# Mean-free rows for the first layer norm, and its squares summed on ScalarE

## The chip, the cores and the metric

The kernel runs on one core of a Trainium2 chip. The metric is the device time of one execution in microseconds (us). The core's engines run beside each other, each with its own queue that it works through in order: TensorE (PE, matmuls into the eight PSUM banks), VectorE (DVE), ScalarE (ACT), GpSimd (POOL) and SyncE (SP, which issues DMAs). They are kept in step by semaphores: an instruction adds to one when it ends, and a later one waits for a count.

## What is computed

8192 tokens of width 128 (32 sequences of 256) go through a gated linear attention, a layer norm, a feed-forward layer of eight experts of which each token uses two, and a second layer norm. Cut to what matters:

```
x = L0_attn_inputs
x = layernorm(x + attention(x))      # o normed per head, times a gate, @ Wo
logits = x @ gate_w.T                # top 2 of 8 experts, softmax weights
x = layernorm(x + experts(x))

def layernorm(x, eps=1e-05):
    m = mean(x); v = var(x)          # along the 128 features
    return (x - m) / sqrt(v + eps)
```

The change is about the first layer norm and the choice of the two experts.

## The kernel before

The program has three stages, one after the other. Stage A is the attention, the first layer norm and the routing, in 16 units of 512 tokens (TL = 4 tiles of 128). Stage B runs the experts in 71 tiles of 256 rows. The last stage adds the two experts' results and does the second layer norm.

Stage A is a software pipeline. Each engine runs a `body(s, k)` per step: step s does the scan of unit s, the norms and the output projection of unit s-1, and the routing's end of unit s-2. Steps 4 to 11 are a hardware loop, the others are written out. The order in every body is written by hand, and an engine that waits holds back all that stands behind it in its body.

In a step VectorE does `log_sigmoid_d` (L825), `keys_values` (L841, four), four scans (L849), `head_sum` and `head_apply` of the unit before (L865, L873), `apply_gate` (L883), four `product`s (L859), and then, at the end of the step, `mask_sums` (L958), `layer_stats` (L891), `top_logits` (L918), `slots` (L976), `layer_aggr` (L899) and `top_experts` (L927, L928). `layer_shift` (L906) comes early in the next step, before the first scan.

PE does in step s: values 1 to 3 of unit s, `residual` (L678) of unit s-1, keys of unit s+1 (after the fourth `keys_values`), `positions`, `turn_o`, decays, values 0, queries, `project_o` (L686), gate inputs, and `heads` (L662), which waits for all four products of unit s. The projections all have line L622.

ScalarE does: `row_fields` (L529), `decay_exp` (L466, which waits for `log_sigmoid_d` and lets the first scan go), `square` (L489, waits for `heads`), `layer_apply` (L515), `head_root`, `copy_k` (L457, waits for the keys), `gates` between two table loads, `softplus_in`, `copy_q`, in steps 12 to 15 `split_lead` (L522), `softplus` (L449, L451), and last `layer_root` (L493, L495).

The rows of the first layer norm lie in PSUM: `residual` multiplies x by an identity and `project_o` adds go @ Wo on top, both with eight more columns for the expert logits (`idn_gw`, `wo_wogw`). Tiles 0 and 1 of a unit lie in bank 6, tiles 2 and 3 in bank 7; `wbank` is the 128 columns of a tile and `lbank` its 8 logits. VectorE reads mean and variance from them, ScalarE makes rstd (`lrs`) as exp(-0.5 ln(var + eps)), VectorE makes the shift -mean*rstd (`lsh`), and `layer_apply` writes rstd*x + shift to `yres`. POOL scatters the rows to the experts' regions in DRAM, eight indirect DMAs per unit, once `yres` and the `slots` of a unit are there.

Of the kernel before, what the change touches and what calls it, by code (L numbers as in the profile page):

```python
# [24 lines left out]
ALU = mybir.AluOpType  # L25
# [3 lines left out]
P = 128  # L29
# [85 lines left out]
def has(s, k, count):  # L115

    return s is None or 0 <= s - k < count
# [1 line left out]


DE = D + E
SETUP = {"ident": P, "gate_w": E, "Wg1": 16, "Wv": D, "bg": 1}
OTHERS = {"center": G * P, "tri": 2 * P, "numbers": 4 * E, "WoT": D, "Wo": D, "Wo_gate": E}


def build(nc, x, projections, setup, others, Wg2, w1, w2, out):
    with ExitStack() as ctx:  # L127
        def sb(name, shape, dt=F32):
            return ctx.enter_context(nc.sbuf_tensor(name, shape, dt))
# [7 lines left out]
        def sem(name):  # L137
            return ctx.enter_context(nc.semaphore(name))
# [23 lines left out]
        setup_c, (idn, gw, wg1, wv_c, bgc) = columns("setup_c", SETUP)  # L162
        others_c, (cen, tri_f, iota_e, wot, wo, wogw) = columns("others_c", OTHERS)
        idn_gw = setup_c[:, 0:DE]
        wo_wogw = others_c[:, sum(OTHERS.values()) - DE:]
        wv = wv_c.rearrange("p (g j h) -> p g j h", g=G, j=2)
        cen = cen.rearrange("p (g d) -> p g d", g=G)
        iota_e = iota_e.rearrange("p (n e) -> p n e", e=E)
# [28 lines left out]
        hrs = sb("hrs", [P, TL * H])  # L197
        on = sb("on", [P, 2, UNIT])
        go = sb("go", [P, UNIT])
        st6 = sb("st6", [P, TL, 6])  # L200
        mv = sb("mv", [P, TL, 2])
        lln = sb("lln", [P, TL])
        lrs = sb("lrs", [P, TL])
        lsh = sb("lsh", [P, TL])
        yres = sb("yres", [P, TT, ROW])
        diff = sb("diff", [P, TL])
        m8 = sb("m8", [P, TL, 8])
# [69 lines left out]
        lchain, lln_sb, lrs_sb, lsh_sb, y_sb = (  # L277
            sem(s) for s in ("lchain", "lln_sb", "lrs_sb", "lsh_sb", "y_sb"))
# [29 lines left out]
        def settle(eng):  # L308


            eng.sem_inc(pool_passed if eng is nc.gpsimd else dve_passed, 1)
# [121 lines left out]
        def _(act):  # L433
# [57 lines left out]
            def root(src, tmp, dst, bias, tmp_sb, dst_sb, n):  # L491

                nc.scalar.activation(tmp, src, ACT.Ln, bias=bias).then_inc(tmp_sb, 1)  # L493
                act.wait_ge(tmp_sb, n + 1)
                nc.scalar.activation(dst, tmp, ACT.Exp, scale=-0.5).then_inc(dst_sb, 1)  # L495

            def head_root(s, k):
                if has(k, 0, UNITS):
                    act.wait_ge(hss_sb, s.n + 1)
                    wait(act, on_sb, s.n)  # L500
                    root(hss[:], hln[:], hrs[:], eps[:, 1:2], hln_sb, hrs_sb, s.n)

            def layer_root(s, k):
                if has(k, 0, UNITS):
                    act.wait_ge(lchain, (s.n + 1) * 8)
                    wait(act, y_sb, s.n * TL)
                    root(mv[:, :, 1], lln[:], lrs[:], eps[:, 0:1], lln_sb, lrs_sb, s.n)

            def layer_apply(s, k):

                if not has(k, 0, UNITS):
                    return
                act.wait_ge(lsh_sb, s.n + 1)
                for t in range(TL):
                    nc.scalar.activation(yres[:, bass.ds(s.n * TL + t, 1), 0:D].rearrange("p a d -> p (a d)"),  # L515
                                         wbank[t], ACT.Identity, bias=lsh[:, t:t + 1], scale=lrs[:, t:t + 1]
                                         ).then_inc(y_sb, 1)

            def split_lead(e):
# [16 lines left out]
            def body(s, k):  # L536
                k1, k2, kn = (None,) * 3 if k is None else (k - 1, k - 2, k + 1)
                row_fields(s - 2, k2)
                decay_exp(s, k)
                square(s - 1, k1)  # L540
                layer_apply(s - 2, k2)
                head_root(s - 1, k1)
                copy_k(s + 1, kn)
                gates(s, k)
                softplus_in(s + 1, kn)
                copy_q(s + 1, kn)
                if k is not None and UNITS - E // 2 <= k < UNITS:
                    split_lead(2 * (k - UNITS + E // 2))
                softplus(s + 1, kn)
                layer_root(s - 1, k1)  # L550
            steps(act, *SA, body)

# [60 lines left out]
        def _(pe):  # L613
# [67 lines left out]
            def project_o(s, k):  # L681
                if not has(k, 0, UNITS):
                    return
                pe.wait_ge(go_sb, s.n + 1)
                for t in range(TL):
                    mm = nc.tensor.matmul(wrows[t], go[:, t * P:(t + 1) * P], wo_wogw,  # L686
                                          start=False, stop=(t % 2 == 1), skip_group_check=True)
                mm.then_inc(wo_ps, 1)

# [27 lines left out]
                stage(Step(0, 0, XB), 0)  # L717
            values(Step(0, 0, XB), 0, 0)
            pe.wait_ge(gw_sb, 1)
            nc.tensor.matmul(ps[:, 7, 0:E], wot, gw, start=True, stop=True).then_inc(wogw_ps, 1)  # L720
            pe.wait_ge(gw_sb, 2)

            def body(s, k):
# [82 lines left out]
        def _(dve):  # L806
# [75 lines left out]
                    wait(dve, wo_ps, s.n)  # L882
                    v.tensor_tensor(go[:], tbank, gate[:, s.par], ALU.mult).then_inc(go_sb, 1)  # L883

            def layer_stats(s, k):

                if not has(k, 0, UNITS):
                    return
                dve.wait_ge(wo_ps, s.n + 1)
                for t in range(TL):  # L890
                    v.bn_stats(st6[:, t, :], wbank[t]).then_inc(lchain, 1)  # L891

            def layer_aggr(s, k):
                if not has(k, 0, UNITS):
                    return
                dve.wait_ge(lchain, s.n * 8 + TL)
                settle(dve)
                for t in range(TL):
                    v.bn_aggr(mv[:, t, :], st6[:, t, :]).then_inc(lchain, 1)  # L899

            def layer_shift(s, k):

                if has(k, 0, UNITS):
                    dve.wait_ge(lrs_sb, s.n + 1)
                    wait(dve, y_sb, s.n * TL)
                    v.scalar_tensor_tensor(out=lsh[:], in0=mv[:, :, 0], scalar=-1.0, in1=lrs[:],  # L906
                                           op0=ALU.mult, op1=ALU.mult).then_inc(lsh_sb, 1)

            def top_logits(s, k):
                if not has(k, 0, UNITS):
                    return
                dve.wait_ge(wo_ps, s.n + 1)
                wait(dve, diff_sb, s.n)
                settle(dve)
                for t in range(TL):
                    v.max(m8[:, t, :], lbank[t]).then_inc(rchain, 1)  # L918

            def top_experts(s, k):  # L920
                if not has(k, 0, UNITS):
                    return
                dve.wait_ge(rchain, s.n * 9 + TL)
                wait(dve, ef_sb, s.n)
                settle(dve)
                for t in range(TL):
                    v.max_index(i8[:, t, :], m8[:, t, :], lbank[t]).then_inc(rchain, 1)  # L927
                v.tensor_tensor(diff[:], m8[:, :, 1], m8[:, :, 0], ALU.subtract).then_inc(diff_sb, 1)  # L928

            def one_hots(s, k):  # L930
                if not has(k, 0, UNITS):
# [56 lines left out]
                            ).then_inc(late_dve, 1)  # L988
            v.tensor_copy(yres[:, :, F_DEST], dest_i[:]).then_inc(dest_sb, 1)
            dve.wait_ge(wogw_ps, 1)  # L990
            v.tensor_copy(wogw, ps[:, 7, 0:E]).then_inc(gw_sb, 1)

            def body(s, k):
                k1, k2, kn = (None,) * 3 if k is None else (k - 1, k - 2, k + 1)
                log_sigmoid_d(s, k)
                one_hots(s - 2, k2)
                keys_values(s, k, 0)
                layer_shift(s - 2, k2)
# [24 lines left out]
                top_experts(s - 1, k1)  # L1023
            steps(dve, *SA, body)


# [182 lines left out]
```

## Time and profile before

| | |
|---|---|
| time, median of 3 runs (us) | 585.04 (584.5 to 587.25) |
| profiled execution: its time / its span (us) | 586.9 / 585.1 |
| busy: PE, VectorE, ScalarE, GpSimd (us) | 502.2, 426.6, 329.3, 305.1 |
| stage A | about 14 to 262 us of the span |
| stage B | about 286 to 560 us |
| mean granted TensorE clock | 0.946 |

A span runs from the first to the last instruction; 1.8 us of the time lie outside it. Line numbers (L891) are those of the kernel before. In a timeline each line begins with the start and the duration in us; consecutive instructions of one form are merged ("x4"), with the stretch from the first start to the last end as duration. Consecutive instructions of an engine overlap by some tens of ns, since the next one starts before the last has written its results. In brackets stands the idle time of the engine before the instruction, and what ended it.

### The profile page before, as it was taken

What the parts mean: (1) busy time and instruction counts of PE and PEld (TensorE: products, weight loads), DVE (VectorE), ACT (ScalarE), POOL (GpSimd) and SP (SyncE); (2) the same over time, 40 slices, a digit from 0 to 9 for tenths busy, and PEclk for the clock granted to TensorE, in tenths of its full rate; (3) what the DMA queues carried; (4) which work ended last, traced back from release to release, by engine and by line L of the source; (5) the groups of instructions that cost most, each with busy time, mean ns of one, the idle gap of its engine ahead of it and who ended that gap; (6) DMA issues with size and microseconds to landing.
All of it is one profiled execution on the core that took longest, in us unless ns stands there. A gap on an engine that the chain in (4) does not pass through costs nothing. (4 is left out here: it accounts for less than half of the span.)

```text
span 585.1 us, 13899 instructions
## 1 busy us (share of the span) xinstructions
PE 502.2 (86%) x3430; PEld 407.3 (70%) x3431; DVE 426.6 (73%) x1468; ACT 329.3 (56%) x746; POOL 305.1 (52%) x296
## 2 busy tenths in 40 slices
PE   5799999999999999640499999999999999994792
PEld 2366666666666666530399999999999999994330
DVE  1799999999999999962256666666666666660595
ACT  1566666666666777440155555555555555553287
POOL 0000766666666666657146666666666666664021
PEclk9999999999999999775599999999999999997798
DMA  8400211211111111013222222222222222221896
GB/s 287 142 20 18 56 56 58 58 57 55 55 55 55 55 38 43 32 45 117 64 60 79 73 75 83 70 77 71 82 74 73 77 79 77 72 64 31 301 339 193
DMA packets 41277, 49.93 MB, mean 85 GB/s; under 512 B 7039, under 2 KB 29828, under 8 KB 41248
## 3 DMA queue, kind: packets, MB, share of 16 engines
q1 hardware_dynamic: 32608, 32.60, 18.6%
q0 software_dynamic: 8640, 17.00, 9.1%
q8 instruction: 11, 0.18, 0.1%
q14 instruction: 18, 0.15, 0.1%
HBM read 27.19 MB, written 23.29 MB: 86 GB/s over the span
## 5 line engine op out<-in xcount | busy, mean ns | idle before, releaser
L405 POOL DMA_INDIRECT expert_rows<-yres,slot x128 | 144.1, 1126 | 135.9 <-ACT yres L529 56.0
L420 POOL DMA_INDIRECT expert_out<-yo,fdst x142 | 152.9, 1077 | 103.2 <-ACT yo L574 81.2
L777 PE MATMUL ps<-w2s,kv 128*128 x1136 | 138.0, 275 | 0.0
L777 PEld LDWEIGHTS ps<-w2s,kv 128*128 128x128 f32 x1136 | 132.9, 192 | 0.0
L622 PE MATMUL ps<-xs,wx 128*128 128x512 f32 x256 | 123.5, 607 | 3.1 <-DVE soft L825 1.7
L762 PE MATMUL ps<-xb,state_r 128*128 128x256 f32 x852 | 120.7, 292 | 0.0
L762 PEld LDWEIGHTS ps<-xb,state_r 128*128 128x128 f32 x852 | 107.5, 193 | 0.3 <-DVE xb L1082 0.3
L562 ACT ACTIVATE kv<-ps 128x512 f32<-128x512 f32 x142 | 85.0, 598 | 21.9 <-PE ps L762 6.6
L574 ACT ACTIVATE yo<-ps,fw 128x128 f32<-128x128 f32 x142 | 44.5, 365 | 89.8 <-PE ps L777 89.8
L662 PEld LDWEIGHTS ps<-others_c,state 128*128 128x128 f32 x512 | 60.6, 198 | 27.0 <-DVE state L859 27.0
L849 DVE TENSOR_TENSOR_SCAN state<-dec,kv 128x512 f32<-128x512 f32 x64 | 77.7, 1215 | 0.7 <-ACT dec L466 0.3
L662 PE MATMUL ps<-others_c,state 128*128 128x128 f32 x512 | 63.6, 284 | 14.3 <-DVE state L859 14.3
L1080 DVE CAST xb<-ps 128x256 fp32r<-128x256 f32 x71 | 30.2, 425 | 60.7 <-PE ps L618 60.7
L622 PEld LDWEIGHTS ps<-xs,wx 128*128 128x128 f32 x256 | 44.6, 193 | 40.5 <-issue 35.0
L1070 DVE CAST state_r<-w1hi 128x512 fp32r x71 | 30.7, 432 | 32.7 <-issue 17.2
L618 PE MATMUL ps<-setup_c,xl 128*128 128x128 f32 x142 | 27.9, 279 | 25.2 <-DMA xl<-expert_rows 25.2
L841 DVE TENSOR_TENSOR kv<-ps,ks 128x512 f32<-128x512 f32 x64 | 42.2, 680 | 0.1
L859 DVE TENSOR_TENSOR state<-qs,state 128x512 f32<-128x512 f32 x64 | 40.4, 671 | 0.0
L618 PEld LDWEIGHTS ps<-setup_c,xl 128*128 128x128 f32 x142 | 18.1, 145 | 25.7 <-issue 24.9
L457 ACT ACTIVATE ks<-ps 128x512 f32<-128x512 f32 x16 | 9.6, 597 | 44.1 <-PE ps L622 44.1
L1082 DVE TENSOR_TENSOR xb<-ps,xb 128x256 fp32r<-128x256 f32 x71 | 30.1, 424 | 2.4
L1071 DVE CAST state_r<-w1lo 128x512 fp32r x71 | 30.1, 423 | 0.0
(118 smaller groups left out, 575.5 us busy)
## 6 DMA issues: line engine op xcount, KB each, us to landing
xl<-expert_rows SPq DMA_DIRECT2D x71, 131.0 KB, 2.0
xs<-x SPq DMA_DIRECT2D x16, 256.0 KB, 2.7
state<-expert_out SPq DMA_DIRECT2D x16, 256.0 KB, 4.6
w1s<-expert_out SPq DMA_DIRECT2D x16, 256.0 KB, 5.1
out<-yres SPq DMA_DIRECT2D x16, 256.0 KB, 3.2
expert_out<-yo,fdst POOLq DMA_INDIRECT x142, 2.3
w1s<-w SPq DMA_DIRECT2D x1, 2048.0 KB, 10.4
w2s<-w SPq DMA_DIRECT2D x8, 256.0 KB, 6.0
```

What stands on the lines that cost most here:

```text
L405: pool.indirect_dma_start(out=rows, out_offset=bass.IndirectOffsetOnAxis(ap=slot[:, s % 2, m:m + 1], axis=0), in_=yres[:, s * TL + t, :], ...
L420: pool.indirect_dma_start(out=ybuf, out_offset=bass.IndirectOffsetOnAxis(ap=fdst[:, s.of(RB), t:t + 1], axis=0), in_=yo[:, s.of(RB), t, :] ...
L562: nc.scalar.activation(hb[:, s.par, 2 * b:2 * b + 2, :].rearrange("p f t -> p (f t)"), ps[:, 2 * s.par + b, :], ACT.Silu).then_inc(h_sb, 1)
L574: nc.scalar.activation(yo[:, s.of(RB), t, :], ps[:, 5 + s.par, t * D:(t + 1) * D], ACT.Copy, scale=fw[:, s.of(RB), t:t + 1]).then_inc(yo_s ...
L618: mm = nc.tensor.transpose(bank[:, t * P:(t + 1) * P], src(t), idn)
L622: nc.tensor.matmul(bank, wx[:, w, :], xs[:, s.of(XB)], start=True, stop=True).then_inc(done, 1)
L662: mm = nc.tensor.matmul(obank[:, t * P:(t + 1) * P], state[:, s.par, g, t * P:(t + 1) * P], cen[:, g, :], start=(g == 0), stop=(g == G - 1))
L762: mm = nc.tensor.matmul(ps[:, 2 * s.par + f // 2, (f % 2) * TS:(f % 2 + 1) * TS], wb1[:, s.par, a, f * P:(f + 1) * P], xb[:, s.par, b, :], ...
L777: mm = nc.tensor.matmul(ps[:, 5 + s.par, t * P:(t + 1) * P], hb[:, s.par, f, t * P:(t + 1) * P], w2s[:, bass.ds(e, 1), f, :].rearrange("p ...
L841: v.tensor_tensor(kv[:, g], vbank[g], ks[:, s.par], ALU.mult).then_inc(kv_sb, 1)
L849: v.tensor_tensor_scan(state[:, s.par, g], dec[:, s.par], kv[:, g], 0.0, ALU.mult, ALU.add).then_inc(scan_sb, 1)
L859: v.tensor_tensor(state[:, s.par, g], qs[:, s.par], state[:, s.par, g], ALU.mult).then_inc(qst_sb, 1)
```

## The change

- The host passes a second identity, `ident_cen` = I - 1/128. `residual` multiplies x by it instead of the identity, and the set-up matmul makes Wo @ (I - 1/128) beside the eight logit columns, so that `wbank` holds rows whose mean is already taken off. `wo_wogw` becomes a tile of its own, copied from PSUM.
- VectorE's `layer_stats`, `layer_aggr` and `layer_shift` go (nine instructions per unit). ScalarE gets `squares`: four Square activations of 128 columns per unit, whose accumulator output is the sum of squares / 128. They stand after `softplus`, ahead of `layer_root`: tiles 2 and 3 first (after `project_o`), then tiles 0 and 1.
- `layer_apply` becomes a Copy with a scale alone; it no longer waits for a shift.
- `top_logits` and `top_experts` become two halves, `top_two(0)` for tiles 0 and 1 and `top_two(2)` for tiles 2 and 3; each has its two `max`, a wait for them, and its two `max_index`. `top_two(0)` stands ahead of `mask_sums`. The two engines take the banks in turn: `top_two(2)` waits for ScalarE's first two squares, and the last two squares wait for `top_two(0)`. `logit_diff` waits for the indices, and then come the `slots`.

```diff
-SETUP = {"ident": P, "gate_w": E, "Wg1": 16, "Wv": D, "bg": 1}
-OTHERS = {..., "WoT": D, "Wo": D, "Wo_gate": E}
+SETUP = {"ident": P, "ident_cen": P, "gate_w": E, "Wg1": 16, "Wv": D, "bg": 1}
+OTHERS = {..., "WoT": D}
-        idn_gw = setup_c[:, 0:DE]
-        wo_wogw = others_c[:, sum(OTHERS.values()) - DE:]
+        idn_gw = setup_c[:, P:P + DE]
+        wo_wogw = sb("wo_wogw", [P, DE])
...
+            def squares(s, k, first):
+                if not has(k, 0, UNITS):
+                    return
+                if first == 2:
+                    act.wait_ge(wo_ps, s.n + 1)
+                    act.wait_ge(hss_sb, s.n + 1)
+                    wait(act, lln_sb, s.n)
+                else:
+                    act.wait_ge(rchain, s.n * 9 + 4)
+                for t in (first, first + 1):
+                    nc.scalar.activation(osq[:, t * P:(t + 1) * P], wbank[t], ACT.Square, scale=D ** -0.5,
+                                         accum_out=msq[:, t:t + 1]).then_inc(msq_sb, 1)
             def layer_root(s, k):
-                    act.wait_ge(lchain, (s.n + 1) * 8)
+                    act.wait_ge(msq_sb, (s.n + 1) * TL)
                     wait(act, y_sb, s.n * TL)
-                    root(mv[:, :, 1], lln[:], lrs[:], eps[:, 0:1], lln_sb, lrs_sb, s.n)
+                    wait(act, field_sb, s.n)
+                    root(msq[:], lln[:], lrs[:], eps[:, 0:1], lln_sb, lrs_sb, s.n)
             def layer_apply(s, k):
-                act.wait_ge(lsh_sb, s.n + 1)
+                act.wait_ge(lrs_sb, s.n + 1)
-                                         wbank[t], ACT.Identity, bias=lsh[:, t:t + 1], scale=lrs[:, t:t + 1]
+                                         wbank[t], ACT.Copy, scale=lrs[:, t:t + 1]
...
                 softplus(s + 1, kn)
+                squares(s - 1, k1, 2)
+                squares(s - 1, k1, 0)
                 layer_root(s - 1, k1)
...
-            nc.tensor.matmul(ps[:, 7, 0:E], wot, gw, start=True, stop=True).then_inc(wogw_ps, 1)
+            nc.tensor.matmul(ps[:, 7, 0:DE], wot, idn_gw, start=True, stop=True).then_inc(wogw_ps, 1)
...
-            def layer_stats(s, k):
-            def layer_aggr(s, k):
-            def layer_shift(s, k):
-            def top_logits(s, k):
-            def top_experts(s, k):
+            def top_two(s, k, first):
+                if not has(k, 0, UNITS):
+                    return
+                if first == 0:
+                    dve.wait_ge(wo_ps, s.n + 1)
+                    wait(dve, diff_sb, s.n)
+                    wait(dve, ef_sb, s.n)
+                else:
+                    dve.wait_ge(msq_sb, s.n * TL + 2)
                 settle(dve)
+                for t in (first, first + 1):
+                    v.max(m8[:, t, :], lbank[t]).then_inc(rchain, 1)
+                dve.wait_ge(rchain, s.n * 9 + 2 * first + 2)
                 settle(dve)
+                for t in (first, first + 1):
                     v.max_index(i8[:, t, :], m8[:, t, :], lbank[t]).then_inc(rchain, 1)
+            def logit_diff(s, k):
+                if has(k, 0, UNITS):
+                    dve.wait_ge(rchain, s.n * 9 + 8)
+                    wait(dve, field_sb, s.n)
+                    v.tensor_tensor(diff[:], m8[:, :, 1], m8[:, :, 0], ALU.subtract).then_inc(diff_sb, 1)
...
-            v.tensor_copy(wogw, ps[:, 7, 0:E]).then_inc(gw_sb, 1)
+            v.tensor_copy(wo_wogw[:], ps[:, 7, 0:DE]).then_inc(gw_sb, 1)
...
                 product(s, k, 3)
+                top_two(s - 1, k1, 0)
                 mask_sums(s - 2, k2)
-                layer_stats(s - 1, k1)
-                top_logits(s - 1, k1)
+                top_two(s - 1, k1, 2)
+                logit_diff(s - 1, k1)
                 slots(s - 2, k2)
-                layer_aggr(s - 1, k1)
-                top_experts(s - 1, k1)
```

## Rows read from the trace of the kernel before

**Rows 1.** 40 to 240 us: stretch, busy PE, PEld, DVE, ACT, POOL, PEclk, DMA, GB/s

```profile
40.00:240.00 200.00, 184.59 (x1060) 123.00 (x1060) 199.61 (x612) 141.07 (x268) 117.52 (x103) 1.00 0.17 51
```

**Rows 2.** Timeline of VectorE in 60 to 92 us: end of one step, beginning of next

```profile
69.46 0.21 DVE L958 TENSOR_REDUCE mask<-mask 128x8 bf16<-128x40 bf16 x1
69.59 0.87 DVE L891 BATCH_NORM_STATS2 st<-ps 128x6 f32<-128x128 f32 x4
70.39 0.37 DVE L918 MAX8 m<-ps 128x8 f32<-128x8 f32 x4
70.68 0.20 DVE L976 TENSOR_REDUCE slot<-sprod 128x8 int32<-128x64 f32 x1
70.80 0.37 DVE L899 BATCH_NORM_AGGREGATE mv<-st 128x2 f32<-128x6 f32 x4
...
71.63 0.14 DVE L928 TENSOR_TENSOR diff<-m 128x4 f32<-128x4 f32 x1
71.70 0.68 DVE L825 SCALAR_TENSOR_TENSOR soft<-ps,soft 128x512 f32<-128x512 f32 x1
...
73.22 1.22 DVE L849 TENSOR_TENSOR_SCAN state<-dec,kv 128x512 f32<-128x512 f32 x1
74.36 0.66 DVE L865 TENSOR_REDUCE hss<-osq 128x64 f32<-128x512 f32 x1
...
75.63 1.28 DVE L841 TENSOR_TENSOR kv<-ps,ks 128x512 f32<-128x512 f32 x2
...
83.98 0.22 DVE L958 TENSOR_REDUCE mask<-mask 128x8 bf16<-128x40 bf16 x1
```

**Rows 3.** Timeline of TensorE in 60 to 90 us

```profile
69.59 3.84 PE L662 MATMUL ps<-others_c,state 128*128 128x128 f32 x32 [0.86 <-DVE state L859]
73.26 2.74 PE L622 MATMUL ps<-xs,wx 128*128 128x512 f32 x6
...
76.97 1.12 PE L622 MATMUL ps<-xs,wx 128*128 128x512 f32 x2
```

**Rows 4.** Timeline of ScalarE in 60 to 92 us

```profile
69.21 0.63 ACT L451 ACTIVATE soft<-soft 128x512 f32<-128x512 f32 x1
71.20 0.30 ACT L493 ACTIVATE lln<-mv,eps 128x4 f32<-128x4 f32 x1 [1.36 <-DVE mv L899]
71.53 0.21 ACT L495 ACTIVATE lrs<-lln 128x4 f32<-128x4 f32 x1
...
72.50 0.63 ACT L466 ACTIVATE dec<-soft 128x510 f32<-128x510 f32 x1 [0.42 <-DVE soft L825]
73.46 0.60 ACT L489 ACTIVATE osq<-ps 128x512 f32<-128x512 f32 x1 [0.34 <-PE ps L662]
...
78.22 0.60 ACT L457 ACTIVATE ks<-ps 128x512 f32<-128x512 f32 x1 [2.23 <-PE ps L622]
```

**Rows 5.** ScalarE's groups by line, 20 to 260 us (busy us, mean ns)

```profile
L515 ACT ACTIVATE yres<-ps,lsh,lrs 128x128 f32 (+1 forms) x61 | 23.0, 463 | 0.1
```

**Rows 6.** The page's costliest groups: stage B's copy with one scale

```profile
L574 ACT ACTIVATE yo<-ps,fw 128x128 f32<-128x128 f32 x142 | 44.5, 365 | 89.8 <-PE ps L777 89.8
```

**Rows 7.** Timeline of VectorE after stage A: a chain of dependent small instructions

```profile
261.18 0.17 DVE L1044 TENSOR_SCALAR cnts<-cnti 128x8 int32<-128x8 int32 x1
261.38 0.17 DVE L1045 CAST ntf<-cnts 128x8 f32<-128x8 int32 x1
```

**Rows 8.** Timeline of VectorE, step 12 and the beginning of step 13

```profile
199.79 0.21 DVE L958 TENSOR_REDUCE mask<-mask 128x8 bf16<-128x40 bf16 x1
...
204.62 0.66 DVE L865 TENSOR_REDUCE hss<-osq 128x64 f32<-128x512 f32 x1
```

**Rows 9.** Timeline of ScalarE in step 12: the end of softplus

```profile
200.49 0.63 ACT L451 ACTIVATE soft<-soft 128x512 f32<-128x512 f32 x1
```

**Rows 10.** Timeline of VectorE at the beginning of stage A

```profile
16.36 0.69 DVE L825 SCALAR_TENSOR_TENSOR soft<-ps,soft 128x512 f32<-128x512 f32 x1 [0.66 <-ACT soft L451]
```

**Rows 11.** Timeline of GpSimd at the end of stage A

```profile
259.38 0.99 POOL L405 DMA_INDIRECT expert_rows<-yres,slot  x1 [2.68 <-DVE slot L976]
```

More of the change, by code:

```diff
@@ L121 @@
 DE = D + E
-SETUP = {"ident": P, "gate_w": E, "Wg1": 16, "Wv": D, "bg": 1}
-OTHERS = {"center": G * P, "tri": 2 * P, "numbers": 4 * E, "WoT": D, "Wo": D, "Wo_gate": E}
+SETUP = {"ident": P, "ident_cen": P, "gate_w": E, "Wg1": 16, "Wv": D, "bg": 1}
+OTHERS = {"center": G * P, "tri": 2 * P, "numbers": 4 * E, "WoT": D}
 def build(nc, x, projections, setup, others, Wg2, w1, w2, out):
@@ L160, in columns @@
             return whole, parts
-        setup_c, (idn, gw, wg1, wv_c, bgc) = columns("setup_c", SETUP)
-        others_c, (cen, tri_f, iota_e, wot, wo, wogw) = columns("others_c", OTHERS)
-        idn_gw = setup_c[:, 0:DE]
-        wo_wogw = others_c[:, sum(OTHERS.values()) - DE:]
+        setup_c, (idn, _, gw, wg1, wv_c, bgc) = columns("setup_c", SETUP)
+        others_c, (cen, tri_f, iota_e, wot) = columns("others_c", OTHERS)
+        idn_gw = setup_c[:, P:P + DE]
+        wo_wogw = sb("wo_wogw", [P, DE])
         wv = wv_c.rearrange("p (g j h) -> p g j h", g=G, j=2)
@@ L199, in build @@
         go = sb("go", [P, UNIT])
-        st6 = sb("st6", [P, TL, 6])
-        mv = sb("mv", [P, TL, 2])
+        msq = sb("msq", [P, TL])
         lln = sb("lln", [P, TL])
         lrs = sb("lrs", [P, TL])
-        lsh = sb("lsh", [P, TL])
         yres = sb("yres", [P, TT, ROW])
@@ L276, in build @@
         on_t, go_sb, wo_ps = sem("on_t"), sem("go_sb"), sem("wo_ps")
-        lchain, lln_sb, lrs_sb, lsh_sb, y_sb = (
-            sem(s) for s in ("lchain", "lln_sb", "lrs_sb", "lsh_sb", "y_sb"))
+        msq_sb, lln_sb, lrs_sb, y_sb = (sem(s) for s in ("msq_sb", "lln_sb", "lrs_sb", "y_sb"))
         w1hi_sb, w1lo_sb = sem("w1hi_sb"), sem("w1lo_sb")
@@ L685, in project_o @@
                 for t in range(TL):
-                    mm = nc.tensor.matmul(wrows[t], go[:, t * P:(t + 1) * P], wo_wogw,
+                    mm = nc.tensor.matmul(wrows[t], go[:, t * P:(t + 1) * P], wo_wogw[:],
                                           start=False, stop=(t % 2 == 1), skip_group_check=True)
@@ L883, in apply_gate @@
                     v.tensor_tensor(go[:], tbank, gate[:, s.par], ALU.mult).then_inc(go_sb, 1)
-            def layer_stats(s, k):
+            def top_two(s, k, first):
                 if not has(k, 0, UNITS):
                     return
-                dve.wait_ge(wo_ps, s.n + 1)
-                for t in range(TL):
-                    v.bn_stats(st6[:, t, :], wbank[t]).then_inc(lchain, 1)
-            def layer_aggr(s, k):
-                if not has(k, 0, UNITS):
-                    return
-                dve.wait_ge(lchain, s.n * 8 + TL)
-                settle(dve)
-                for t in range(TL):
-                    v.bn_aggr(mv[:, t, :], st6[:, t, :]).then_inc(lchain, 1)
@@ L901, in layer_shift @@
-            def layer_shift(s, k):
-                if has(k, 0, UNITS):
[L904 to L907, printed above, removed]
-            def top_logits(s, k):
[L912 to L918, printed above, removed]
@@ L920, in top_experts @@
-            def top_experts(s, k):
[L921 to L928, printed above, removed]
+                if first == 0:
[4 more added lines that the diff above has]
+                    dve.wait_ge(msq_sb, s.n * TL + 2)
@@ new lines, in top_two @@
+                settle(dve)
+                for t in (first, first + 1):
+                    v.max(m8[:, t, :], lbank[t]).then_inc(rchain, 1)
+                dve.wait_ge(rchain, s.n * 9 + 2 * first + 2)
+                settle(dve)
+                for t in (first, first + 1):
+                    v.max_index(i8[:, t, :], m8[:, t, :], lbank[t]).then_inc(rchain, 1)
+            def logit_diff(s, k):
+                if has(k, 0, UNITS):
+                    dve.wait_ge(rchain, s.n * 9 + 8)
+                    wait(dve, field_sb, s.n)
+                    v.tensor_tensor(diff[:], m8[:, :, 1], m8[:, :, 0], ALU.subtract).then_inc(diff_sb, 1)
@@ L997, in body @@
                 keys_values(s, k, 0)
-                layer_shift(s - 2, k2)
                 scan(s, k, 0)
@@ L1197 @@
         [np.concatenate([Wk, Wk], 1), np.concatenate([Wq, Wq], 1), np.asarray(L0_attn_Wg)], 1))
-    arrays["setup"] = beside(SETUP, np.eye(P, dtype=f32), np.asarray(L0_ffn_gate_w).T, L0_attn_Wg1,
+    arrays["setup"] = beside(SETUP, np.eye(P, dtype=f32), (np.eye(P) - 1.0 / D).astype(f32), np.asarray(L0_ffn_gate_w).T, L0_attn_Wg1,
                              np.asarray(L0_attn_Wv).reshape(D, H, G, 2).transpose(0, 2, 3, 1), L0_attn_bg)
-    arrays["others"] = beside(OTHERS, center, triangle, numbers, np.asarray(L0_attn_Wo).T, L0_attn_Wo, np.zeros((P, E), f32))
+    arrays["others"] = beside(OTHERS, center, triangle, numbers, np.asarray(L0_attn_Wo).T)
     nc = _bacc.Bacc("TRN2", target_bir_lowering=False, num_devices=1)
```

## The prediction

> **What bounds the kernel now.** First I read the busy time by stretch, then the timelines of the three engines over one ordinary step. From 40 to 240 us VectorE is busy for 199.6 of 200 us, TensorE for 184.6 and ScalarE for 141 [rows 1]. So VectorE looks like the bound of stage A, and the change takes nine VectorE instructions out of each of 16 units. But TensorE has little room, and the question is what is late next. Time in a step is counted here from the start of the mask sum, "0" (69.46 us in the step shown); the next 0 is at 83.98, a period of 14.52 [rows 2]. From 69.46 to step 12's 0 at 199.79 are nine periods of 14.48 on average [rows 2, 8].
>
> Two circles close a period.
> - VectorE's own: from 0 through the norm's and the ranking's small instructions to log_sigmoid_d at +2.24, the first scan at +3.76, head_sum at +4.90, the fourth keys_values at +6.77 (second of the pair at 75.63, 0.60 later), and 7.75 us of further work to the next 0 [rows 2].
> - TensorE's: heads start at +0.13, when the products are there (the 0.86 us before them is its only notable wait); values 1 to 3 follow and end at 76.00, +6.54 [rows 3]. VectorE's fourth keys_values needs the last of them. How long after a matmul's end its reader starts: 0.03 us from heads (73.43) to the square (73.46), 0.13 from the keys (78.09) to their copy [rows 3, 4]. So the fourth keys_values can't start before +6.57 to +6.67, and with 7.75 behind it a period can't fall under 14.32 to 14.42. Against the mean of 14.48 that is 0.06 to 0.16 us per step, whatever VectorE saves. I take 0.10.
>
> **What the change takes away.** Of VectorE per unit: four statistics, 0.80 (69.59 to 70.39); four aggregates, 0.29 (taken as the four max, 70.39 to 70.68, of the same kind); the shift. The shift lies between log_sigmoid_d and the first scan, where VectorE in the end waits for ScalarE's decay (72.50 + 0.63 = 73.13, scan at 73.22), so it gives nothing. The 1.09 us all lie between 0 and +2.24 [rows 2, 4].
>
> **What it adds on VectorE.** The ranking costs as before, 0.29 for four max and 0.83 - 0.29 = 0.54 for four index searches (70.80 to 71.63 holds these and the aggregates), but each half now waits for its own max. A dependent small instruction starts 0.20 after the one it waits for (261.18 to 261.38), an independent one 0.07 (four max in 0.29) [rows 2, 7]. So a half is 0.07 + 0.20 + 0.27 = 0.54, and logit_diff comes 0.11 later. The Trainium skill ("VectorE: DVE Perf Modes", The DRAIN you can't avoid) says that a semaphore after each of a chain of instructions costs nothing; the small chain in rows 7 says 0.13 each. By the page a half would be 0.41, the 0.11 would go, and the sum below would be +0.5 instead of +1.2; I go by the row.
>
> **What it adds on ScalarE.** The trace shows no activation with an accumulator, so the spacing q of two squares is bounded. From below: 61 instructions of layer_apply are busy for 23.0 us in all, 1.51 per four at 0.463 each, so they start (1.51 - 0.463) / 3 = 0.35 apart; each carries two per-partition operands, and one such operand costs 0.463 - 0.365 = 0.10 [rows 5, 6]; without them 0.15 is left. From above: an activation of 0.463 - 0.20 = 0.27 that overlaps with nothing, and the sum's read as a small activation of its own, 0.21 [rows 4]: 0.48. A gain is excluded, since it is new work. I take the middle, q = 0.32, as neither end's row is nearer, and keep 0.15 and 0.48.
>
> **The new waits.** After its softplus (ends at 69.84, +0.38) ScalarE does squares 2 and 3, then 0 and 1, then the root (0.33 + 0.21), then row_fields (0.21 as the root's second half), then the decay [rows 4]. The project_o that squares wait for ended long before.
> - Chain A, VectorE waiting for ScalarE: top_two(2) starts when two squares are there, 0.38 + 2q + 0.10 for write and wake-up (as rows 3 and 4 show up to 0.13), which is +1.12; VectorE is ready at 0.54 + 0.13 = +0.67, so it waits 0.45. Queued behind are logit_diff, the slots (POOL's scatter waits for them) and log_sigmoid_d. Then 0.54, 0.11, diff 0.07, slots 0.12 (70.68 to 70.80): log_sigmoid_d at +1.96 instead of +2.24. From there to the decay 0.76 (0.80 here, a little less in other steps), to the scan 0.73, to head_sum 1.14 [rows 2, 4]. head_sum at 3.95 + 2q = +4.59.
> - Chain B, ScalarE itself late: 0.38 + 4q + 0.08 + 0.54 + 0.21 = decay at 1.21 + 4q, head_sum at 3.08 + 4q = +4.36.
> - TensorE: the bound above; head_sum as in the trace less 0.10, some +4.76 (its square ends at 74.06, so that it couldn't start before +4.65 either).
>
> The latest counts. In steps 2 to 11 that is TensorE: -0.10 each, -1.0 us in ten steps. Chain A would take over at q = 0.40, and chain B would cost time from q = 0.44 or so.
>
> In steps 12 to 14 ScalarE has a split_lead in front of softplus, which there ends at 200.49 + 0.63 = 201.12, +1.33 instead of +0.38 [rows 8, 9]. Before, that lay in ScalarE's idle time (1.36 us in the ordinary step ahead of the root [rows 4]). Now VectorE's second half stands behind it: chain A gives 3.95 + 0.95 + 0.64 = +5.54 against the +4.83 of 199.79 to 204.62 [rows 8]. 0.71 us in each of three steps, +2.1 us.
>
> **Edits at nothing.** layer_apply is shorter by 4 x 0.10 [rows 5, 6] and no longer waits for a shift: TensorE's residual, its reader, stands after values 3, so nothing waits. The set-up matmul and its copy are 128 columns wider: under 0.35 us ahead of a log_sigmoid_d that VectorE awaits for 0.66 us [rows 10]; past that cover it would cost what is over. The constants that are loaded change by 4 KB of 860. Step 1 has the squares but little else in that part, I take 0. No DMA is moved past a queue.
>
> **The end of stage A.** Stage B waits for POOL's last sixteen scatters; the first of them, at 259.38, waits for the slots of unit 14 [rows 11], which on VectorE stand behind unit 15's part of the norm: statistics and max before, 1.09 us from project_o's end, then slots. After: half 0.54, mask sum 0.13, wait 0.10, half 0.54 and diff 0.18: 1.5. Against these +0.4 stands the shorter layer_apply of unit 14, 0.4 ahead of the residual that project_o waits for in this drain. Together +0.1, between -0.4 and +0.5. Stage B is untouched.
>
> **Sum.** -1.0 + 2.1 + 0.1 = +1.2 us: 588.1 on the profiled execution's own 586.9 (span 585.1), which lies 0.3% above the median. On the median 585.04 that is 586.2.
>
> **Rivals.**
> - *VectorE's whole saving is had.* 1.09 less 0.37 of added stalls is 0.72 in each of 14 steps: -10 us, 575. For it speaks VectorE's 99.8% [rows 1]; against it TensorE's circle, which leaves 0.16 at most, and ScalarE's position behind softplus. 0.05.
> - *ScalarE becomes the bound* (ends slower). The mechanism is the accumulator's read: if it makes each square stand alone, q = 0.48, chain B gives +5.00 in ordinary steps (0.14 over the mean's 4.86, 1.4 in ten) and 5.00 + 0.95 = 5.95 in three (+3.4), with +0.3 at the end: +5, 590. It decides from q = 0.44, where three steps at +0.97 make 2.9 us. Were q 0.6, the ten steps would cost 0.6 each and the three 1.6, +11, 596. For it: the place right ahead of the decay on which VectorE waits; against it: 59 us of ScalarE's 200 are idle [rows 1], and q would have to be near its upper end. 0.20.
> - *Cheap squares, the same verdict.* With q = 0.15 the three steps lose 0.4 each, and the ten gain up to 0.16: -0.4 + 0.1 at most, 584.7. That lies within the forecast's band.
> - *The ranking doesn't run beside the squares.* Then top_two(2) waits longer than 0.45; that is chain A with a larger q, and priced there.
>
> **Chances.** About 0.5%, 2.9 us, is what a measurement of this kernel can tell from no change: 582.1 to 588.0. The forecast and the cheap squares end within: 0.75. Faster: 0.05, the first rival. Slower: 0.20, the second. Range: q from 0.15 to 0.48 with the end's -0.4 to +0.5 gives 584.2 to 590.5, widened below by the page's free semaphores (0.7) and by the runs' own spread (0.5 under the median): 583.0 to 591.0.
>
> **What the profile after would show.** Squares 0.3 apart; VectorE idle for about half a microsecond ahead of each second half, released by ScalarE, and 1.4 in steps 12 to 14; TensorE's wait ahead of heads unchanged near 0.86, but VectorE now waiting for values 3 at its fourth keys_values; periods of 14.38 in steps 2 to 11, 15.2 in 12 to 14. Wrong if the period falls under 14.3 (TensorE's circle misread), or if the decay starts later than 0.8 after log_sigmoid_d in ordinary steps (chain B).

## The result and the profile after

The changed kernel took 590.69 us (median of four runs, 588.87 to 592.31) against 585.03 for the kernel before (four runs, 584.50 to 587.25): a ratio of 1.0089, 95% interval 1.0049 to 1.0128, slower. A second comparison with more runs, the first experiment below, gave 589.88 against 587.78, 1.0037 [1.0017 to 1.0057]. The changed kernel came out alike both times; the median of the kernel before moved from 585 to 588, its single runs from 583 to 590. So the changed kernel is slower; its loss lies between 0.2 and 1.3% by the two intervals. The two profiled executions differ by 2.0 us (588.87 and 586.9; spans 587.0 and 585.1).

"0" is again the end of a step's products on VectorE; before, the mask sum stood there, now the first max. First, VectorE in an ordinary step of the changed kernel (start, duration, in brackets the idle time ahead and who ended it), the counterpart of rows 2:

```profile
83.75 0.24 DVE L911 MAX8 m<-ps 128x8 f32<-128x8 f32 x2
84.14 0.09 DVE L915 MATCH_VALUE_LOAD i<-m,ps 128x8 f32 x1 [0.15 <-DVE m L911]
...
84.44 0.21 DVE L951 TENSOR_REDUCE mask<-mask 128x8 bf16<-128x40 bf16 x1
...
84.82 0.25 DVE L911 MAX8 m<-ps 128x8 f32<-128x8 f32 x2 [0.17 <-ACT osq L511]
...
85.63 0.17 DVE L921 TENSOR_TENSOR diff<-m 128x4 f32<-128x4 f32 x1
...
85.88 0.68 DVE L839 SCALAR_TENSOR_TENSOR soft<-ps,soft 128x512 f32<-128x512 f32 x1
...
87.33 1.23 DVE L863 TENSOR_TENSOR_SCAN state<-dec,kv 128x512 f32<-128x512 f32 x1
88.47 0.66 DVE L879 TENSOR_REDUCE hss<-osq 128x64 f32<-128x512 f32 x1
...
89.77 1.27 DVE L855 TENSOR_TENSOR kv<-ps,ks 128x512 f32<-128x512 f32 x2
```

log_sigmoid_d starts at +2.13 (it was +2.24), head_sum at +4.72 (4.90), the fourth keys_values at +6.62 (6.77). VectorE waits for ScalarE's squares for 0.17 us (0.45 was forecast), and 0.15 us for its own max ahead of the index search, which starts 0.30 us after the second max. ScalarE in the same step, the counterpart of rows 4:

```profile
83.53 0.63 ACT L448 ACTIVATE soft<-soft 128x512 f32<-128x512 f32 x1
84.07 0.26 ACT L511 ACTIVATE osq<-ps 128x128 f32<-128x128 f32 x1
84.22 0.19 ACT L511 ACTIVATION_READ_ACCUMULATOR osq<-ps 128x1 f32 x1
84.32 0.27 ACT L511 ACTIVATE osq<-ps 128x128 f32<-128x128 f32 x1
84.47 0.20 ACT L511 ACTIVATION_READ_ACCUMULATOR osq<-ps 128x1 f32 x1
...
85.22 0.30 ACT L490 ACTIVATE lln<-msq,eps 128x4 f32<-128x4 f32 x1
...
86.60 0.63 ACT L463 ACTIVATE dec<-soft 128x510 f32<-128x510 f32 x1 [0.65 <-DVE soft L839]
```

The squares start 0.25 apart, each with a second instruction that reads the accumulator. ScalarE is not late: it waits 0.65 us for VectorE ahead of the decay. TensorE, the counterpart of rows 3:

```profile
83.89 3.84 PE L676 MATMUL ps<-others_c,state 128*128 128x128 f32 x32 [0.87 <-DVE state L873]
87.56 2.74 PE L636 MATMUL ps<-xs,wx 128*128 128x512 f32 x6
```

Its values end at 90.30, +6.55, as before, and VectorE's fourth keys_values starts 0.07 later; the pair of keys_values shows no wait for them (1.27 us long, 1.28 before), though the prediction expected one. Now step 12, the counterpart of rows 8 and 9, first VectorE, then the end of ScalarE's softplus:

```profile
199.64 0.24 DVE L911 MAX8 m<-ps 128x8 f32<-128x8 f32 x2
...
201.64 0.25 DVE L911 MAX8 m<-ps 128x8 f32<-128x8 f32 x2 [1.11 <-ACT osq L511]
...
202.67 0.68 DVE L839 SCALAR_TENSOR_TENSOR soft<-ps,soft 128x512 f32<-128x512 f32 x1
...
205.26 0.66 DVE L879 TENSOR_REDUCE hss<-osq 128x64 f32<-128x512 f32 x1
```

```profile
200.34 0.63 ACT L448 ACTIVATE soft<-soft 128x512 f32<-128x512 f32 x1
```

Here VectorE stands idle for 1.11 us, and head_sum comes at +5.62 against +4.83. Steps 12 to 14 have this wait (1.4 us was forecast), so that the periods that end in steps 13 to 15 are long.

The account of the two profiled executions goes by the start of the last three products of each step (L859 before, L873 after); "from step a" means from that point of step a:

| stretch | before (us) | after (us) | difference |
|---|---|---|---|
| from step 1 (38.84 / 38.65) to step 12 (198.00 / 197.86) | 159.16 | 159.21 | +0.05 |
| to step 15 (241.73 / 243.63) | 43.73 | 45.77 | +2.04 |
| to the first scatter of unit 14 (259.38 / 261.06) | 17.65 | 17.43 | -0.22 |
| to stage B's first row tile on TensorE (285.76 / 287.28) | 26.38 | 26.22 | -0.16 |
| to its seventh (304.99 / 305.61) | 19.23 | 18.33 | -0.90 |
| to its 71st (524.29 / 526.20) | 219.30 | 220.59 | +1.29 |
| span | 585.1 | 587.0 | +1.9 |

Two rows hide something. From step 12 to 15 the changed kernel's three periods are 0.80 longer each, 2.4 us; but the kernel before has 0.37 us too much in its period that ends in step 15 (14.82), where VectorE stands idle for 0.31 us ahead of a scan with no engine awaited:

```profile
232.72 1.22 DVE L849 TENSOR_TENSOR_SCAN state<-dec,kv 128x512 f32<-128x512 f32 x1 [0.31 <-issue]
```

And stage B isn't alike. Its seventh and its 71st row tile on TensorE, before and after:

```profile
304.99 0.38 PE L618 MATMUL ps<-setup_c,xl 128*128 128x128 f32 x2
...
524.29 0.38 PE L618 MATMUL ps<-setup_c,xl 128*128 128x128 f32 x2
```

```profile
305.61 0.38 PE L632 MATMUL ps<-setup_c,xl 128*128 128x128 f32 x2
...
526.20 0.38 PE L632 MATMUL ps<-setup_c,xl 128*128 128x128 f32 x2
```

A row tile takes 3.427 us before and 3.447 after. These 64 tiles take 219.30 or 219.31 us in all four profiles with the old arithmetic (before, and experiments 4 to 6), and 220.58 to 220.59 in all eight with the new. The change alters no instruction of stage B; why its tiles are longer is open. In this pair the 1.29 us are nearly hidden by the first six tiles: behind some 25 us without a matmul TensorE's granted clock is at its lower level (0.50, 1.2 GHz) in both profiles from 288 to 292 us, and from 292 to 293 it is 0.65 on average in that of before and 0.99 in that of after, though there stage B begins 1.5 us later.

From 40 to 240 us VectorE is now busy for 188.5 us instead of 199.6 [rows 1], ScalarE for 148.3 instead of 141.1, TensorE for 184.3 as before: the eleven us that the change took from VectorE are idle time now.

```profile
40.00:240.00 200.00, 184.34 (x1060) 123.22 (x1060) 188.51 (x480) 148.33 (x378) 125.23 (x101) 1.00 0.16 50
```

### The profile page after: what moved, and what is told of

Same layout as the page of the kernel before. It is cut to its first block and busy times, and to the rows that moved or that the text cites. A ratio compares the mean times of both kernels' runs of the same rounds, so it can differ in the third digit from the quotient of the medians.

```text
span 587.0 us, 13932 instructions
## 1 busy us (share of the span) xinstructions
PE 502.1 (86%) x3430; PEld 407.7 (69%) x3431; DVE 416.5 (71%) x1324; ACT 339.9 (58%) x874; POOL 314.2 (54%) x296
## 5 line engine op out<-in xcount | busy, mean ns | idle before, releaser
L402 POOL DMA_INDIRECT expert_rows<-yres,slot x128 | 154.9, 1210 | 126.6 <-issue 92.9
L417 POOL DMA_INDIRECT expert_out<-yo,fdst x142 | 151.2, 1065 | 105.3 <-ACT yo L588 83.3
L873 DVE TENSOR_TENSOR state<-qs,state 128x512 f32<-128x512 f32 x64 | 40.5, 673 | 0.0
```

Source lines behind the costliest of these rows:

```text
L402: pool.indirect_dma_start(out=rows, out_offset=bass.IndirectOffsetOnAxis(ap=slot[:, s % 2, m:m + 1], axis=0), in_=yres[:, s * TL + t, :], ...
L417: pool.indirect_dma_start(out=ybuf, out_offset=bass.IndirectOffsetOnAxis(ap=fdst[:, s.of(RB), t:t + 1], axis=0), in_=yo[:, s.of(RB), t, :] ...
L873: v.tensor_tensor(state[:, s.par, g], qs[:, s.par], state[:, s.par, g], ALU.mult).then_inc(qst_sb, 1)
```

## The experiments

Every ratio is against the kernel before, run beside it on the same chip. "Products" are the periods between the last three products of successive steps; quiet or ordinary steps are those with neither a split copy nor the turn of the hardware loop (step 8).

**1. The changed kernel again, over more runs.** No edit.

> The changed kernel, unaltered. In its profile the steps with the split copies (12 to 14) have periods of 15.26 us against 14.45 before, 2.4 us in all, the loop's turn costs 0.4, the other steps gain 0.09 each, and the span is 1.9 us longer, while the medians differ by 5.6 us. Theory 1 (the steps are all there is): over five rounds the difference is 2 to 3 us, 587 to 588. Theory 2 (something beyond stage A is slower too): 4 to 6 us stay, and the profile shows them after 262 us.

Measured: 589.88 us (12 runs) against 587.78 (29 runs), 1.0037 [1.0017 to 1.0057], +2.2 us. Its products repeat those of the first profile: 14.35 to 14.36 in quiet steps, 15.25 to 15.26 in steps 13 to 15. Theory 1 has the median, but theory 2 is right in part: stage B's tiles are 1.3 us longer in this profile too. Other stretches move between two profiles of the same kernel: the first step's last products stand at 24.51 and 25.18 us, the stretch from step 15 to the first scatter of unit 14 takes 17.43 and 16.50, and stage B, from its first row tile to the start of its last output matmuls, 243.8 and 244.5 (243.4 in the profile of before).

**2. The split copy where ScalarE idles.**

```diff
+                if k is not None and UNITS - E // 2 <= k < UNITS:
+                    split_lead(2 * (k - UNITS + E // 2))
                 copy_k(s + 1, kn)
                 gates(s, k)
                 softplus_in(s + 1, kn)
                 copy_q(s + 1, kn)
-                if k is not None and UNITS - E // 2 <= k < UNITS:
-                    split_lead(2 * (k - UNITS + E // 2))
```

> Of the changed kernel only the place of split_lead is altered: ahead of copy_k, where ScalarE idles 2.5 us, instead of ahead of softplus. Theory 1 (VectorE's second half stands behind softplus, and 1.06 us of split copy in front of that is paid in full): the periods of steps 12 to 14 fall from 15.26 to 14.36 to 14.45, 2.4 to 2.7 us less than the changed kernel. Rival (those steps are long because ScalarE as a whole is full, its decay late): moving the copy within a step changes nothing, 15.2 stays.

Measured: 587.30 us, 0.9999 [0.9977 to 1.0021]. The last products of steps 12 to 15 on VectorE:

```profile
198.36 1.86 DVE L873 TENSOR_TENSOR state<-qs,state 128x512 f32<-128x512 f32 x3
...
212.71 1.87 DVE L873 TENSOR_TENSOR state<-qs,state 128x512 f32<-128x512 f32 x3
...
227.06 1.87 DVE L873 TENSOR_TENSOR state<-qs,state 128x512 f32<-128x512 f32 x3
...
241.41 1.86 DVE L873 TENSOR_TENSOR state<-qs,state 128x512 f32<-128x512 f32 x3
```

The periods are 14.35 each; from step 12 to 15 it is 43.05 us instead of 45.77. The place of one copy in ScalarE's order is 2.7 us, as theory 1 has it, and with it goes the whole loss in stage A: from step 1 to 15 this kernel takes 202.23 us, the kernel before 202.89. Stage B's 1.3 us stay.

**3. The first two squares ahead of softplus.**

```diff
                 copy_q(s + 1, kn)
+                squares(s - 1, k1, 2)
                 ...split_lead
                 softplus(s + 1, kn)
-                squares(s - 1, k1, 2)
                 squares(s - 1, k1, 0)
```

> Of the changed kernel only the place of the first two squares is altered: right after copy_q, ahead of split_lead and softplus; they are over before VectorE has ranked its first half. Theory 1 (VectorE's wait for these squares makes the long steps, TensorE's circle bounds the others): VectorE's idle time ahead of its second max goes from 0.17 and 1.1 us to none; ordinary periods stay at 14.34 to 14.40, steps 12 to 14 fall to the same; 2.5 to 3 us less than the changed kernel. Rival (that wait bounds the ordinary steps too): ordinary periods fall by 0.17 or more, another 2 us less. If softplus, now 0.5 us later, becomes the bound: periods over 14.5.

Measured: 586.98 us, 0.9974 [0.9957 to 0.9991], a little faster than the median of before (a difference as small as this hangs on which runs of before are in it, as said at the end of the next section). VectorE no longer waits ahead of its second max, as here in step 12 (no bracket), but ordinary periods stay at 14.34 to 14.35; those that end in steps 13 to 15 are 14.42 to 14.44.

```profile
201.36 0.24 DVE L911 MAX8 m<-ps 128x8 f32<-128x8 f32 x2
```

Theory 1 again: the wait made the long steps and no others; without it something else holds the ordinary ones at 14.35.

**4. The kernel before without its statistics.** Mean and variance of the first layer norm are left out.

```diff
-                layer_stats(s - 1, k1)
                 top_logits(s - 1, k1)
                 slots(s - 2, k2)
-                layer_aggr(s - 1, k1)
                 top_experts(s - 1, k1)
 ...
-                    act.wait_ge(lchain, (s.n + 1) * 8)
+                    act.wait_ge(wo_ps, s.n + 1)
 ...
+            v.memset(mv[:], 0.5)
```

> The kernel before, without its statistics and aggregates: mean and variance of the first layer norm are left out and read as 0.5 (nothing else waits on them; the shift stays). VectorE has 1.09 us less work per step and no wait added. Theory 1 (a circle through TensorE's heads, values 1 to 3 and the fourth keys_values has only 0.1 us more room than VectorE): ordinary periods 14.33 to 14.40 instead of 14.46, 1.5 us less in 15 steps, 583 to 584, VectorE idle for about 1 us per step. Rival (VectorE alone is the bound): periods 13.4, 16 us less, 569.

Measured: 583.05 us, 0.9913 [0.9883 to 0.9943]; 581.8 us of span against 585.1. VectorE:

```profile
70.32 0.21 DVE L959 TENSOR_REDUCE mask<-mask 128x8 bf16<-128x40 bf16 x1
...
74.96 0.69 DVE L866 TENSOR_REDUCE hss<-osq 128x64 f32<-128x512 f32 x1 [0.56 <-ACT osq L489]
...
76.25 1.43 DVE L842 TENSOR_TENSOR kv<-ps,ks 128x512 f32<-128x512 f32 x2
...
84.79 0.21 DVE L959 TENSOR_REDUCE mask<-mask 128x8 bf16<-128x40 bf16 x1
```

With 1.09 us less to do and no new wait, the periods are 14.34 to 14.36 in all steps but those that end at 4 and 8 (14.47, 14.46). Most of the rest of the saving is idle time: 0.56 ahead of head_sum, which waits for the square of TensorE's heads, and some 0.15 in the pair of keys_values, 1.43 us long instead of 1.28 [rows 2]. TensorE's circle is where the prediction put it. The median fell by more than the 1.5 us expected, some 5. The span is 3.3 us shorter: 1.8 from step 0 to 15, 2.4 from there to stage B's first row tile, 0.8 in stage B's first six tiles (the other 64 take 219.30 as before), against 1.6 more ahead of step 0 and behind those tiles.

**5 to 7. One projection out of TensorE's circle.** Values 1 (the second of a unit's four projections of values) go ahead of the heads, into the 0.87 us in which TensorE waits there, and use the bank that copy_q has freed; VectorE does keys_values 1 ahead of head_sum. In the kernel before, in the one without statistics, and in the changed one.

```diff
-        vbank = (kbank, dbank, qbank, kbank)
+        vbank = (kbank, qbank, dbank, kbank)
 ...
-                    free = (k_sb, lsd_sb, q_sb, kv_sb)[g]
+                    free = (k_sb, q_sb, lsd_sb, kv_sb)[g]
 ...
             def body(s, k):
-                values(s, k, 1)
                 values(s, k, 2)
 ...
                 gate_inputs(s + 1, kn)
+                values(s + 1, kn, 1)
                 heads(s, k)
 ...
-                head_sum(s - 1, k1)
                 keys_values(s, k, 1)
+                head_sum(s - 1, k1)
```

> The kernel before with another order and nothing left out: values 1 take bank 3 (free after copy_q) instead of bank 1 and are issued ahead of the heads, where TensorE waits 0.86 us; VectorE does keys_values 1 ahead of head_sum. This takes one projection, 0.86 us, out of TensorE's circle. Theory 1 (VectorE, busy without a gap, bounds the kernel before): periods stay at 14.45, the time within 0.3% of before. Rival (TensorE's circle bounds it): periods fall by 0.3 or more, 4 us less.

Measured: 586.15 us, 1.0001 [0.9973 to 1.0030]; periods 14.45 to 14.46. Two successive steps:

```profile
157.46 1.87 DVE L860 TENSOR_TENSOR state<-qs,state 128x512 f32<-128x512 f32 x3
...
171.92 1.87 DVE L860 TENSOR_TENSOR state<-qs,state 128x512 f32<-128x512 f32 x3
```

> The same order, and statistics and aggregates left out as in no_stats. Theory 1 (without them VectorE had 1.09 us less to do per step, and TensorE's circle let only 0.1 of it through): with the projection out of the circle the periods fall from 14.35 to 13.6 to 13.9, another 6 to 10 us less than no_stats. Rival (something else, the square or ScalarE's run from keys to softplus, is late at the same point): periods stay over 14.2.

Measured: 579.82 us, 0.9881 [0.9848 to 0.9913]; periods 13.91 outside the loop, 14.07 to 14.08 in most of it:

```profile
151.77 1.87 DVE L861 TENSOR_TENSOR state<-qs,state 128x512 f32<-128x512 f32 x3
...
165.84 1.87 DVE L861 TENSOR_TENSOR state<-qs,state 128x512 f32<-128x512 f32 x3
```

> The changed kernel with the same order of values 1, nothing else altered. Theory 1 (in the changed kernel VectorE's path by the two waits on ScalarE is as late as TensorE's circle: head_sum at +4.72, fourth keys_values at +6.62): ordinary periods fall by 0.1 at most, to 14.25 to 14.36; steps 12 to 14 stay near 15.2. Rival (the new waits cost nothing in ordinary steps, only TensorE's circle holds them): 13.6 to 13.9 as without statistics.

Measured: 591.85 us, 1.0083 [1.0051 to 1.0116]; ordinary periods 14.37, steps 13 to 15 15.25 to 15.27. VectorE in an ordinary step:

```profile
172.23 0.24 DVE L912 MAX8 m<-ps 128x8 f32<-128x8 f32 x2
...
173.30 0.25 DVE L912 MAX8 m<-ps 128x8 f32<-128x8 f32 x2 [0.18 <-ACT osq L511]
...
174.36 0.68 DVE L840 SCALAR_TENSOR_TENSOR soft<-ps,soft 128x512 f32<-128x512 f32 x1
...
178.25 1.27 DVE L856 TENSOR_TENSOR kv<-ps,ks 128x512 f32<-128x512 f32 x2
```

The three together tell the bounds apart. Before, VectorE alone is the bound: a shorter circle changes nothing. Without statistics TensorE's circle is: shortened, it gives another 0.27 to 0.44 us per step (4.4 us from step 0 to 15; the time fell by less than I expected, and the first step is 0.6 us longer in this order). In the changed kernel the circle isn't the only bound: the same order gives nothing, since VectorE's own path by its waits for the max and for the squares (fourth keys_values at 178.25 + 0.60, +6.62 again) is as late; TensorE's values now end at 177.92, +5.69. Experiment 3 is the other half: without the wait for the squares TensorE's circle still holds the step at 14.35.

**8. The change's arithmetic, in another order.** All four squares ahead of softplus, split_lead ahead of copy_k, VectorE's ranking whole and interleaved as before the change, and values 1 ahead of the heads as in 5 to 7.

```diff
                 copy_q(s + 1, kn)
+                squares(s - 1, k1)
                 softplus(s + 1, kn)
-                squares(s - 1, k1, 2)
-                squares(s - 1, k1, 0)
 ...
-                top_two(s - 1, k1, 0)
                 mask_sums(s - 2, k2)
-                top_two(s - 1, k1, 2)
-                logit_diff(s - 1, k1)
+                top_logits(s - 1, k1)
                 slots(s - 2, k2)
+                top_experts(s - 1, k1)
```

> The changed kernel's arithmetic in another order: all four squares right after copy_q and ahead of softplus, split_lead ahead of copy_k, VectorE's ranking whole and behind the four squares (mask sums, max, slots, index searches), values 1 ahead of the heads. Theory 1 (the arithmetic saves VectorE 1.09 us a step, and the waits and TensorE's circle kept it): log_sigmoid_d at +1.4 instead of +2.1, periods 13.7 to 14.0, also in steps 12 to 14, 6 to 10 us less than before, 0.985. Rival (softplus, 1 us later, or the squares' wait for project_o become the bound): periods 14.2 or more.

Measured: 580.44 us against 587.37, 0.9889 [0.9857 to 0.9922], faster than both kernels (stage B's longer tiles included). VectorE, then TensorE:

```profile
168.66 0.21 DVE L944 TENSOR_REDUCE mask<-mask 128x8 bf16<-128x40 bf16 x1
169.10 0.39 DVE L903 MAX8 m<-ps 128x8 f32<-128x8 f32 x4 [0.22 <-ACT osq L508]
...
170.32 0.68 DVE L836 SCALAR_TENSOR_TENSOR soft<-ps,soft 128x512 f32<-128x512 f32 x1
...
174.26 1.28 DVE L852 TENSOR_TENSOR kv<-ps,ks 128x512 f32<-128x512 f32 x2
...
182.60 0.22 DVE L944 TENSOR_REDUCE mask<-mask 128x8 bf16<-128x40 bf16 x1
```

```profile
166.91 2.16 PE L632 MATMUL ps<-xs,wx 128*128 128x512 f32 x4
168.90 3.73 PE L672 MATMUL ps<-others_c,state 128*128 128x128 f32 x32
```

log_sigmoid_d starts at +1.66 (I expected +1.4), periods are 13.87 to 13.98, in steps 12 to 15 too (to 14.01), but 14.30 and 14.22 in steps 4 and 8; TensorE goes into the heads without a wait. The arithmetic of the change can be worth its while; in the changed kernel's order it wasn't. These are four edits of the order together, and no run shows the share of each.

**9. VectorE's loop written out,** in the changed kernel and in the eighth.

```diff
-            steps(dve, *SA, body)
+            for k in range(UNITS + 2):
+                body(Step(k // XB, k % XB, XB), k)
```

> The changed kernel with VectorE's loop over steps 4 to 11 written out; the other engines keep theirs. In the changed kernel the periods that end in steps 4, 6 and 8 are 14.60, 14.61 and 15.04 against 14.36 elsewhere, with VectorE idle and no other engine awaited. Theory 1 (VectorE's sequencer, which no longer runs ahead of the engine behind the new waits, shows the loop's turn and its own instruction supply): at least the 0.4 to 0.7 of step 8 goes, all of steps 2 to 11 near 14.36 to 14.45. Rival (it is another engine's turn, or the scatters' DMAs): 15.04 at step 8 stays.

> squares_first with VectorE's loop written out. Its periods were 14.30 in step 4 and 14.22 in step 8 against 13.94 elsewhere. Theory 1: both fall to 13.95 to 14.1, 0.3 to 0.6 us less, within what the time's interval can't tell: 0.988 again. Rival: the longer program costs time of its own, periods above 14.0 throughout.

In the changed kernel VectorE had two idle times in the loop that no engine explains, one between two index searches, one at the loop's turn. The second fence shows the last products of steps 7 and 8:

```profile
100.00 0.09 DVE L915 MATCH_VALUE_LOAD i<-m,ps 128x8 f32 x1 [0.18 <-issue]
...
129.82 0.69 DVE L839 SCALAR_TENSOR_TENSOR soft<-ps,soft 128x512 f32<-128x512 f32 x1 [0.34 <-issue]
```

```profile
125.31 1.87 DVE L873 TENSOR_TENSOR state<-qs,state 128x512 f32<-128x512 f32 x3
...
140.35 1.86 DVE L873 TENSOR_TENSOR state<-qs,state 128x512 f32<-128x512 f32 x3
```

Written out, these two products stand at

```profile
125.22 1.87 DVE L873 TENSOR_TENSOR state<-qs,state 128x512 f32<-128x512 f32 x3
...
139.62 1.86 DVE L873 TENSOR_TENSOR state<-qs,state 128x512 f32<-128x512 f32 x3
```

14.40 apart instead of 15.04; the periods that end in steps 4 and 6 fall from 14.60 and 14.61 to 14.47 and 14.36. A period of 14.46 appears in step 11. From step 1 to 12 it takes 158.10 us instead of 159.21, 1.06 less than the kernel before. The kernel before was not run with its loop written out. Its one time, 588.88 us, says nothing at this size. The eighth kernel written out: 580.55 us, 0.9864 [0.9843 to 0.9885]; steps 4 and 8 go from 14.30 and 14.22 to 13.89 and 13.91, another stall of 0.3 appears in step 9, and its own time is the same.

## Why the prediction was right, and where it was off

The forecast was 586.2 us in 583.0 to 591.0. Both medians lie in the range (590.69 and 589.88), and the profiled difference of 2.0 us is near the forecast's 1.2; the first comparison's ratio of 1.0089 is beyond the 0.5% that I called no change, the second's 1.0037 within it. Some of this is luck. The medians lie in the upper part of the range, which was there for expensive squares (590 us), and these didn't happen; and the sum came near the profiles because a gain that failed to come (+1.05) and a term that it lacked (stage B, +1.29) stand against 1.5 us that this pair of profiles gained elsewhere. By its steps:

- *VectorE is the bound before, with TensorE's circle close behind* held. The floor was put at 14.32 to 14.42 us per step; without statistics it is 14.35 (experiment 4), and a shorter circle frees more only then (5 and 6). The rival "VectorE's whole saving is had" falls with experiment 4: 1.09 us less work gave 0.1.
- *The split copies* carry stage A's loss, as said: +2.04 us from step 12 to 15 against +2.1, and experiment 2 takes them away whole. That the two agree so well is chance: each step costs 0.80, not 0.71, and the 0.37 us of the kernel before in step 15 take the difference back. Within a step two errors nearly cancel: the squares stand 0.25 apart, not 0.32, and a half of the ranking takes 0.69 us (83.75 to 84.44), not 0.54.
- *The half of the ranking* is the term that was mis-sized. I priced a dependent instruction at 0.20 from start to start by the small chain [rows 7]; the index search starts 0.30 after the second max, with 0.15 us of idle time ahead in most steps (15 such waits, 2.5 us, from 60 to 200 us). So chain A puts head_sum at +4.72, not +4.59, and in ordinary steps it is as late as TensorE, which the prediction had as the only bound: shown by experiment 7.
- *-1.0 us in steps 2 to 11* became +0.05 from step 1 to 12. The quiet steps gained the 0.10 each (14.36 after, 14.46 before); the loop's turn (+0.41) and the steps that end in 4 and 6 (+0.08 and +0.17) gave it back. This was missing from the sum: written out (experiment 9), the gain is there, 1.06 us.
- *The end of stage A* was put at +0.1 (-0.4 to +0.5) and came to -0.22, in the second profile of the changed kernel to -1.15: it moves by more than the term.
- *Stage B is untouched* failed: its tiles cost 1.29 us, by a cause that stays open.
- *ScalarE as the bound* (q = 0.48) didn't happen: q is 0.25, and ScalarE waits 0.65 us ahead of the decay in the ordinary step.
- *Free semaphores.* The wait between the max and the index search costs 0.15 us of idle time here. The Trainium skill ("VectorE: DVE Perf Modes", The DRAIN you can't avoid) found no extra cost for a semaphore after each of eight tensor_copy instructions. The trace doesn't bear this out for these small instructions, and going by rows 7 was right, though 0.20 was still too little.

What stays open is the size of the loss in the time. The runs of the kernel before in the second comparison fall into three groups by mean granted clock: six at 0.949 with 584.5 to 585.1 us, nine at 0.944 to 0.946 with 586.5 to 587.8, fourteen at 0.937 to 0.940 with 588.4 to 589.8. The changed kernel's twelve runs all have 0.947 to 0.950 and 588.7 to 591.3. So the median of before depends on how many of its runs fall into each group, and the first comparison's four runs of it, 584.50 to 587.25, have none as long as the third group's; that fits the move from 585 to 588. By medians the changed kernel is 5.1 us behind the first group, 2.7 behind the second and 0.8 behind the third. The profiles hold 1.9 us in stage A and 1.3 in stage B, 3.2 together; no run separates these from what the clock does.

## What to carry to other kernels

An engine that is busy all the time may be the bound by a tenth of a microsecond only: before its work is moved, follow the other engines' circle through the same step and take the difference, not the work, as the gain. When work goes to an engine with idle time, what counts is where in its order the work lands: right behind a long chain on which the first engine then waits, the free 29% of ScalarE [rows 1] were no use; with the squares a few lines earlier, and three more edits of the order, the same arithmetic was worth 1.1%. What stood in that idle time at no cost (a 1.06 us copy in three steps) becomes the cost. And when two profiles agree with a sum, compare the stages that the change should have left alone too.

## What the runs showed of the hardware

An accumulator output on ScalarE is an instruction of its own, ACTIVATION_READ_ACCUMULATOR, 0.19 to 0.22 us long but overlapped: a 128x128 Square from PSUM with its sum takes a slot of 0.25 us. A loop's turn on VectorE cost 0.17 us before the change (14.63 against 14.46 in step 8) and 0.68 after it (15.04 against 14.36), and 0.04 when written out. Without statistics it cost 0.11 (experiment 4), with the first squares ahead of softplus 0.41 (experiment 3); why it depends on the kernel isn't shown.
